# Column maxima by two strided reduces, and PSUM operands in the fourth attention layer, in an eight-layer transformer kernel

## The chip, the cores and the metric

One core of one Trainium2 chip runs the whole kernel in one launch. The time is the device time of that launch in microseconds. The kernel before took 2457.62 us, the median of three runs (2456.78 to 2461.76).

## The reference, cut to what matters

The model has four pairs of a cross-attention layer and a feed-forward layer over 8 batches of 56 queries (width 128), with a context of 1500 positions for each batch. The change touches attention layers 0, 1 and 3. Layers 0 and 1 have 16 heads of 8 channels; layer 1 adds a mask; layer 3 has 16 heads of 64 channels, attends to the 1500 normalized context rows and to the 56 queries themselves (1556 keys), and normalizes the context first.

```
xn   = layernorm(ctx) * ln1_w + ln1_b                      # layer 3 only
s    = einsum('bhqa,bhka->bhqk', q, k) * scale
w    = softmax(s, axis=-1)
out  = einsum('bhqk,bhka->bhqa', w, v) ; out = merge(out) @ Wo
```

## The kernel before, in words

**Units.** Attention works on units of half a batch: 8 heads times 56 queries are 448 columns (`UNIT`), and there are 16 units in a layer. Scores are held transposed, keys on the partitions: 12 chunks of 125 keys (`CH`, `CK`), and in layer 3 a 13th chunk of 56 keys. The scores of a unit lie in `ST` (seen as `SU[partition, buffer, chunk, column]`), two buffers of 13 chunks.

**A slot** (one for each unit u, functions `slot` of every engine) does the softmax of unit u, the weighted sum of unit u-1 and the scores of unit u+1. Four slots are one turn of a loop. The order inside each engine is written out by hand, and semaphores join the engines:

- TensorE multiplies each chunk's scores into one of four PSUM banks (`score`, L605), ScalarE copies each bank to `ST` (`copy_out`, L1097), and VectorE takes the running maximum over the chunks (`chunk_max`, L1386): chunks 0,1 and 2,3 start two accumulators in `ACC`, later chunks go alternately into one of them, and `join_max` (L1403) joins the two. So each unit has 11 `tensor_tensor` instructions of 448 columns in layers 0 and 1, and 12 in layer 3.
- TensorE turns the result (`maxima_turn`, L613), four transposes into PSUM tile `TR`. It waits there both for the chunk maxima of u and for the output of unit u-2, which VectorE makes right behind `join_max` (`output`, L1441). Everything that TensorE does in the slot, the next scores above all, stands behind this wait. The start of this instruction (L617) is called **the turn** in this text.
- VectorE reduces the transposed maxima to one number for each column (`column_max`, L1418) and makes a diagonal of them (`diagonal`, L1409, an instruction of 112 x 448 with `ident` and the small tile as operands); TensorE spreads it over the partitions by a matmul (`maxima_spread`, L621); VectorE subtracts it in three parts (`shift`, L1424), and ScalarE takes the exponentials in place (`exps`, L1101).
- In layer 3, GpSimd adds the exponentials over the chunks (`sums3`), VectorE inverts the sums and makes a second diagonal (`sums`, L1435), and TensorE spreads that too (`sums_spread`, L661) behind the second part of the weighted sum.
- `batch_in` (L1363) stands in the even slots, for the next batch: in layer 0 it takes the context's row statistics; in layer 3 it normalizes the context `NAT` with 12 `tensor_scalar` instructions, each with a row mean and a row factor read from `cmv` and `crs` in SBUF. The transposes of `NAT` on TensorE and GpSimd's `values3` wait for it.

**VectorE's order in a slot:** `column_max`, two shifts, (`sums` in layer 3), the maxima of chunks 0 to 3, the third shift, (`batch_in` of layer 3), the maxima of 4 to 7 (with the residual add of an odd slot among them), (`batch_in` of layer 0), the maxima of the rest, `join_max`, `output`.

SP's queue loads `NAT` for the next batch when its readers are done, GpSimd's queue makes the head-masked queries in layers 0 and 1 (L384) and, in layer 3, keys, values and sums.

Of the kernel before, what the change touches and what calls it, by code (L numbers as in the profile page):

```python
# [12 lines left out]
ALU = mybir.AluOpType  # L13
ACT = mybir.ActivationFunctionType
X_AX = mybir.AxisListType.X
# [71 lines left out]
MARKS = {0: 56, 1: 52, 3: 52}  # L87
# [27 lines left out]
def megakernel(nc, A, scratch, out):  # L115
    ctx = ExitStack()
    with ctx:
# [78 lines left out]
        ST = sb("ST", [128, 2, (CH + 1) * UNIT])  # L196
# [11 lines left out]
        ACC = sb("ACC", [CK, 2, 2, UNIT])  # L208
        rmx = sb("rmx", [PAIR, 4])
# [58 lines left out]
        PM = ctx.enter_context(nc.psum_tensor("PM", [128, 512], F32))  # L268

# [282 lines left out]
        def _(pe):  # L552
# [8 lines left out]
            def unit_pe(layer):  # L561
# [51 lines left out]
                def maxima_turn(u, up):  # L613

                    pe.wait_ge(S(f"chunk_max{layer}"), u + 1)
                    for i in range(4):
                        mm = pe.transpose(TR[0:PAIR, 0, i * CK:(i + 1) * CK],  # L617
                                          ACC[:, up, 0, i * PAIR:(i + 1) * PAIR], ident[0:CK, 0:CK])
# [423 lines left out]
        def _(act):  # L1042
# [16 lines left out]
            def unit_act(layer):  # L1059
# [37 lines left out]
                def copy_out(ring, c, vp):  # L1097
                    o = bank(ring)
                    act.activation(SU[0:size(c), vp, c, :], o[0:size(c), 0:UNIT], ACT.Copy).then_inc(used, 1)  # L1099
# [231 lines left out]
        def _(dve):  # L1331
# [25 lines left out]
            def unit_dve(layer):  # L1357
# [5 lines left out]
                def batch_in(cnt, i, b):  # L1363
# [10 lines left out]
                    if layer == 3:  # L1374
                        dve.wait_ge(S("nat_in3"), 16 * (b + 1))
                        for c in range(CH):
                            ins = dve.tensor_scalar(  # L1377
                                NAT[:, c, :], NAT[:, c, :],
                                cmv[:, bass.ds(b * CH + c, 1), 0:1].rearrange("p a s -> p (a s)"),
                                crs[:, bass.ds(b * CH + c, 1)], ALU.subtract, ALU.mult)  # L1380
                        ins.then_inc(S("cn_ready"), 1)
# [4 lines left out]
                def chunk_max(cnt, ring, c, vp, last):  # L1386

                    _, n = ring.next()
                    if c in (0, 2):
                        return  # L1390
                    dve.wait_ge(used, n)
                    k = size(c)
                    if c in (1, 3):
                        a = c // 2
                        last[a] = cnt.mark(dve.tensor_tensor(ACC[:, vp, a, :], SU[0:CK, vp, c - 1, :],
                                                             SU[0:CK, vp, c, :], ALU.max))
                        return
                    a = c % 2
                    dve.wait_ge(chain, last[a])
                    last[a] = cnt.mark(dve.tensor_tensor(ACC[0:k, vp, a, :], ACC[0:k, vp, a, :],  # L1400
# [360 lines left out]
```

## Time and profile before

| what | value |
|---|---|
| median of three runs | 2457.62 us |
| the profiled execution: its time | 2459.91 us |
| its span, first to last instruction | 2458.2 us |
| TensorE busy | 1968.0 us (80%) |
| VectorE busy | 1796.6 us (73%) |
| ScalarE busy | 1047.3 us (43%) |
| GpSimd busy | 935.9 us (38%) |
| DMA, mean over the span | 20 GB/s |
| mean granted TensorE clock | 0.832 of full |
| chain that ended last | TensorE 45%, VectorE 19%, "issue" 18%, GpSimd 9%, ScalarE 7% |

Read from the top: the profiled execution took 1.71 us more than its span, and 2.29 us more than the median of the runs. No engine is busy throughout, and the DMA queues are nearly idle. The chain of waits, followed back from the last instruction, changes between TensorE and VectorE, so both the amount of work on an engine and the moment at which a result is handed over can set the time. "Issue" is time in which an engine waited for nothing that the profile shows. L-numbers are lines of the kernel.

### The profile page before, as it was taken

The numbers are of one execution on the slowest core, as the hardware profiler recorded it, in microseconds if no ns is written. First come the engines' busy times: TensorE is split into PE (matmuls) and PEld (weight loads), VectorE is DVE, ScalarE is ACT, GpSimd is POOL, SyncE is SP. The second block draws the span as 40 slices with busy tenths as digits, with TensorE's granted clock in tenths as the row PEclk, the third lists the DMA queues.
The fourth block names the chain that finished last, engine by engine and source line by source line (L and its number), as shares of the span: only waits on it lengthen the run. The fifth ranks groups of instructions, "written<-read, shape, count | busy, mean of one in ns | idle before, by whom it ended". The sixth has DMA issues, their size and how long they took to land.

```text
span 2458.2 us, 30876 instructions
## 1 busy us (share of the span) xinstructions
PE 1968.0 (80%) x9904; PEld 1202.4 (49%) x9904; DVE 1796.6 (73%) x2890; ACT 1047.3 (43%) x1534; POOL 935.9 (38%) x382
## 2 busy tenths in 40 slices
PE   5888986799997958777878787777686788888887
PEld 3454545455554436555655555555534344344444
DVE  3877771577675369888989889899522888888872
ACT  4666651566664333433333333333324444434441
POOL 2000300000000036665666666666402656566552
PEclk9999995899997976877667776776577999999997
DMA  2101220000000020000000000000000000000000
GB/s 63 51 26 50 80 57 1 13 26 13 25 25 14 0 66 1 26 0 26 0 26 25 1 25 0 26 0 13 0 3 30 19 13 13 12 9 4 12 0 4
DMA packets 13283, 49.12 MB, mean 20 GB/s; under 512 B 2039, under 2 KB 4904, under 8 KB 13058
## 3 DMA queue, kind: packets, MB, share of 16 engines
q1 hardware_dynamic: 9730, 38.64, 4.7%
q0 software_dynamic: 3456, 9.37, 1.3%
q8 instruction: 38, 0.62, 0.1%
q14 instruction: 59, 0.48, 0.1%
HBM read 41.64 MB, written 6.37 MB: 20 GB/s over the span
## 4 chain that ended last, share of the span: by engine, by line
PE 45%; DVE 19%; issue 18%; POOL 9%; ACT 7%; DVEq 1%; DMA 0%; ACTq 0%; POOLq 0%
PE PS L609 13%; POOL ST L457 5%; DVE ST L1428 4%; POOL ST L461 3%; PE PO L818 3%; DVE m L1562 3%; PE PS L799 3%; DVE VV L1566 3%; DVE NAT L1377 2%; PE PS L968 2%; PE TR L624 2%; PE PS L595 2%; PE PS L601 2%; PE PM L956 2%; PE PO L637 2%
## 5 line engine op out<-in xcount | busy, mean ns | idle before, releaser
L609 PE MATMUL PS<-QP,KTT 128*125 128x448 f32 (+1 forms) x1184 | 529.7, 564 | 33.8 <-ACT ST L1099 32.5
L457 POOL TENSOR_SCALAR ST<-ST,limit 128x1500 f32<-128x1500 f32 x64 | 303.2, 4737 | 316.6 <-DVE limit L1603 275.3
L1104 ACT ACTIVATE ST<-ST 125x1792 f32<-125x1792 f32 x144 | 245.3, 1704 | 373.1 <-DVE ST L1428 370.7
L1562 DVE MAX8 m<-VV 128x8 f32<-128x750 f32 x384 | 347.2, 931 | 15.6
L1099 ACT ACTIVATE ST<-PS 125x448 f32<-125x448 f32 (+1 forms) x592 | 297.5, 549 | 127.1 <-PE PS L609 126.3
L818 PE MATMUL PO<-VV,ST 125*128 125x17 f32 x1536 | 276.4, 324 | 83.4 <-ACT ST L1214 83.4
L1400 DVE TENSOR_TENSOR ACC<-ACC,ST 125x448 f32<-125x448 f32 (+1 forms) x400 | 281.7, 743 | 80.0 <-ACT ST L1099 73.2
L1428 DVE TENSOR_TENSOR ST<-ST,TR 125x1792 f32<-125x1792 f32 x144 | 286.1, 2015 | 64.5 <-PE TR L624 64.5
L609 PEld LDWEIGHTS PS<-QP,KTT 128*125 128x125 f32 (+1 forms) x1184 | 218.1, 192 | 211.4 <-issue 151.4
L818 PEld LDWEIGHTS PO<-VV,ST 125*128 125x128 f32 x1536 | 273.5, 271 | 97.7 <-ACT ST L1214 97.7
L799 PE MATMUL PS<-KTT,QB 128*128 128x500 f32 x384 | 264.5, 846 | 18.1 <-ACT KTT L1180 12.8
L384 POOL TENSOR_TENSOR QP<-QT,hmask 128x896 f32<-128x896 f32 x16 | 29.7, 1860 | 630.2 <-PE PO L642 490.1
L1196 ACT ACTIVATE ST<-ST,nb 128x1500 f32<-128x1500 f32 x64 | 98.9, 1545 | 348.7 <-POOL ST L461 346.3
L1566 DVE MATCH_REPLACE8 VV<-m,VV 128x750 f32<-128x750 f32 x256 | 235.3, 922 | 0.0
L461 POOL TENSOR_TENSOR ST<-ST 128x1500 f32<-128x1500 f32 x64 | 227.1, 3548 | 17.9 <-POOL ST L457 17.9
L811 PE MATMUL TR<-ident,ST 128*125 128x128 f32 x768 | 146.9, 340 | 97.9 <-POOL ST L461 87.6
L811 PEld LDWEIGHTS TR<-ident,ST 128*125 128x125 f32 x768 | 126.1, 239 | 141.5 <-issue 141.5
L524 POOL TENSOR_TENSOR SUB<-SUB,ST 125x896 f32<-125x896 f32 x64 | 140.3, 2193 | 66.8 <-ACT ST L1107 44.6
L799 PEld LDWEIGHTS PS<-KTT,QB 128*128 128x128 f32 x384 | 101.3, 281 | 130.1 <-issue 123.3
L1579 DVE TENSOR_TENSOR VV<-ST 128x750 f32<-128x750 f32 x64 | 120.5, 1883 | 54.6 <-ACT ST L1184 37.1
L1214 ACT ACTIVATE ST<-TR 125x512 f32<-125x512 f32 x192 | 107.4, 595 | 120.2 <-PE TR L811 120.1
L1184 ACT ACTIVATE ST<-PS 128x1500 f32<-128x1500 f32 x64 | 90.2, 1410 | 42.0 <-PE PS L799 41.9
(304 smaller groups left out, 2534.0 us busy)
## 6 DMA issues: line engine op xcount, KB each, us to landing
NAT<-in_ctx SPq DMA_DIRECT2D x24, 750.0 KB
CT<-ctx_transposed SPq DMA_DIRECT2D x16, 750.0 KB, 4.4
ctx_transposed<-CT SPq DMA_DIRECT2D x8, 750.0 KB, 3.4
big<-in_L_ffn_W POOLq DMA_DIRECT2D x2, 2048.0 KB, 12.5
big<-in_L_ffn_We POOLq DMA_DIRECT2D x2, 1024.0 KB, 7.4
ST<-in_L_xattn_Wkv POOLq DMA_DIRECT2D x1, 1024.0 KB, 5.8
wo<-in_L_xattn_Wo POOLq DMA_DIRECT2D x1, 512.0 KB, 12.7
ST<-in_L_xattn_Wq POOLq DMA_DIRECT2D x1, 512.0 KB, 4.0
```

The lines of the kernel that those rows point to most:

```text
L457: pool.tensor_scalar(P[:, j % 2, :], SC[:, j % 2, :], limit[:, j % 2:j % 2 + 1], None, ALU.is_ge).then_inc(S("reached"), 1)
L461: pool.tensor_tensor(P[:, j % 2, :], P[:, j % 2, :], E[:, :], ALU.mult).then_inc(S("p_ready2"), 1)
L609: pe.matmul(o, KTT[:, par, c * CK:c * CK + size(c)], QP[:, par, half * UNIT:(half + 1) * UNIT], start=(layer != 1), stop=True).then_inc(ma ...
L799: mm = pe.matmul(PS[:, n, 0:500], QB[:, 2 * j:2 * j + 2, :], KT[:, n * 500:(n + 1) * 500], start=True, stop=True)
L811: mm = pe.transpose(TR[0:CK, i % 2, n * 128:(n + 1) * 128], P[:, j % 2, c * CK:(c + 1) * CK], ident[:, :])
L818: mm = pe.matmul(PO[:, j * VW:(j + 1) * VW], PT[0:CK, j % 2, c, :], VP[0:CK, 0, c, j, :], start=(c == 0), stop=(c == CH - 1))
L1099: act.activation(SU[0:size(c), vp, c, :], o[0:size(c), 0:UNIT], ACT.Copy).then_inc(used, 1)
L1104: ins = act.activation(w, w, ACT.Exp, scale=SCALES[layer])
L1400: last[a] = cnt.mark(dve.tensor_tensor(ACC[0:k, vp, a, :], ACC[0:k, vp, a, :], SU[0:k, vp, c, :], ALU.max))
L1428: ins = dve.tensor_tensor(w, w, TR[0:CK, 1, 0:UNIT].rearrange("p (a n) -> p a n", a=1) .to_broadcast([CK, 4, UNIT]), ALU.subtract)
L1562: return mark(dve.max(into[:, 8 * r:8 * r + 8], of))
L1566: return mark(dve.match_replace(out=of, in_to_replace=found[:, 8 * r:8 * r + 8], in_values=of, imm_value=LOWEST))
```

## The change

Three things are done.

1. `chunk_max` no longer takes one instruction for each chunk. When chunk 7 has been copied, one `tensor_reduce` takes the maximum over chunks 0 to 7 for all 448 columns and writes it to the slot behind the last chunk (`ST` grows by one chunk for this). When the last chunk has been copied, a second `tensor_reduce` goes over chunks 8 to the last and that extra slot, 5 slots in layers 0 and 1 and 6 in layer 3, and writes `ACC`, which is now one buffer. Both read with the chunk innermost, so that each element lies 448 words from the one before. `join_max` is gone. In layer 3 the rows of chunk 12 beyond the 56 keys are read as well; two memsets ahead of the layer fill them with a very low number, and ScalarE's copy of that chunk waits once for them. In VectorE's order, the third shift now follows the second (and `sums`) directly, the first reduce stands where the maximum of chunk 7 stood, the second where that of the last chunk stood.
2. The small operands of both diagonals (`rmx`, and `rdu` in layer 3) lie in unused columns of PSUM tile `TR`.
3. `batch_in` of layer 3 copies the 12 row means and 12 row factors into unused columns of `TR` and normalizes `NAT` with two instructions of 125 x 1536 (subtract, multiply) whose second operand is the PSUM copy, broadcast.

```diff
--- before.py
+++ after.py
@@ -84,7 +84,9 @@
         return self.base + self.k
 
 
-MARKS = {0: 56, 1: 52, 3: 52}
+MARKS = {0: 20, 1: 16, 3: 16}
+FIRST = 8
+SLOTS = CH + 2
 
 
 class Ring:
@@ -193,7 +195,7 @@
         QT = sb("QT", [D, T])
         QB = sb("QB", [D, NH, HQ])
         QP = sb("QP", [D, 2, NH * NQ])
-        ST = sb("ST", [128, 2, (CH + 1) * UNIT])
+        ST = sb("ST", [128, 2, SLOTS * UNIT])
         SU = ST[:, :, :].rearrange("p u (c n) -> p u c n", n=UNIT)
         flat = ST[:, :, :].rearrange("p u n -> p (u n)")
         RAW = flat[:, 0:11 * D].rearrange("p (n d) -> p n d", d=D)
@@ -205,8 +207,7 @@
         MI = flat[0:NQ, 11 * D:11 * D + NK].bitcast(I32)
         MM = sb("MM", [128, NK], BF16)
         I8 = sb("I8", [128, UNIT], BF16)
-        ACC = sb("ACC", [CK, 2, 2, UNIT])
-        rmx = sb("rmx", [PAIR, 4])
+        ACC = sb("ACC", [CK, UNIT])
         DG = sb("DG", [PAIR, 4, PAIR])
         PSUMS = SUB[0:CK, 0:2, :]
         SUMS = SUB[0:CK, 2, :]
@@ -266,6 +267,11 @@
         TR = ctx.enter_context(nc.psum_tensor("TR", [128, 2, 512], F32))
         PO = ctx.enter_context(nc.psum_tensor("PO", [128, 512], F32))
         PM = ctx.enter_context(nc.psum_tensor("PM", [128, 512], F32))
+
+        RMX = TR[0:PAIR, 0, 504:508]
+        RDU = TR[0:PAIR, 0, 508:512]
+        ROWM = TR[0:CK, 1, UNIT:UNIT + CH]
+        ROWR = TR[0:CK, 1, UNIT + CH:UNIT + 2 * CH]
 
         RAWS = ["L0_ffn_wf", "L0_ffn_uf", "L0_ffn_wi", "L0_ffn_ui", "L0_ffn_wc", "L0_ffn_uc",
                 "L0_ffn_wo", "L0_ffn_uo", "L2_xattn_Wq", "L2_xattn_Wk", "L3_ffn_W"]
@@ -615,7 +621,7 @@
                     pe.wait_ge(S(f"chunk_max{layer}"), u + 1)
                     for i in range(4):
                         mm = pe.transpose(TR[0:PAIR, 0, i * CK:(i + 1) * CK],
-                                          ACC[:, up, 0, i * PAIR:(i + 1) * PAIR], ident[0:CK, 0:CK])
+                                          ACC[:, i * PAIR:(i + 1) * PAIR], ident[0:CK, 0:CK])
                     mm.then_inc(S(f"max_turned{layer}"), 1)
 
                 def maxima_spread(u):
@@ -1096,6 +1102,8 @@
 
                 def copy_out(ring, c, vp):
                     o = bank(ring)
+                    if layer == 3 and c == CH:
+                        act.wait_ge(S("edge_filled"), 2)
                     act.activation(SU[0:size(c), vp, c, :], o[0:size(c), 0:UNIT], ACT.Copy).then_inc(used, 1)
 
                 def exps(u, up, p):
@@ -1372,13 +1380,17 @@
                         dve.wait_ge(chain, cnt.mark(ins))
                         dve.tensor_copy(cmv[:, bass.ds(b * CH, CH), :], cmvb[:, :, :]).then_inc(S("nat_used0"), 1)
                     if layer == 3:
+                        dve.tensor_copy(ROWM, cmv[:, bass.ds(b * CH, CH), 0:1].rearrange("p c a -> p (c a)"))
+                        rows_in = cnt.mark(dve.tensor_copy(ROWR, crs[:, bass.ds(b * CH, CH)]))
                         dve.wait_ge(S("nat_in3"), 16 * (b + 1))
-                        for c in range(CH):
-                            ins = dve.tensor_scalar(
-                                NAT[:, c, :], NAT[:, c, :],
-                                cmv[:, bass.ds(b * CH + c, 1), 0:1].rearrange("p a s -> p (a s)"),
-                                crs[:, bass.ds(b * CH + c, 1)], ALU.subtract, ALU.mult)
-                        ins.then_inc(S("cn_ready"), 1)
+                        dve.wait_ge(chain, rows_in)
+                        dve.wait_ge(chain, cnt.mark(dve.tensor_tensor(
+                            NAT[:, :, :], NAT[:, :, :],
+                            ROWM.rearrange("p (c a) -> p c a", a=1).to_broadcast([CK, CH, D]), ALU.subtract)))
+                        dve.tensor_tensor(
+                            NAT[:, :, :], NAT[:, :, :],
+                            ROWR.rearrange("p (c a) -> p c a", a=1).to_broadcast([CK, CH, D]), ALU.mult)\
+                           .then_inc(S("cn_ready"), 1)
 
                 def size(c):
                     return CK if c < CH else NQ
@@ -1386,25 +1398,17 @@
                 def chunk_max(cnt, ring, c, vp, last):
 
                     _, n = ring.next()
-                    if c in (0, 2):
-                        return
-                    dve.wait_ge(used, n)
-                    k = size(c)
-                    if c in (1, 3):
-                        a = c // 2
-                        last[a] = cnt.mark(dve.tensor_tensor(ACC[:, vp, a, :], SU[0:CK, vp, c - 1, :],
-                                                             SU[0:CK, vp, c, :], ALU.max))
-                        return
-                    a = c % 2
-                    dve.wait_ge(chain, last[a])
-                    last[a] = cnt.mark(dve.tensor_tensor(ACC[0:k, vp, a, :], ACC[0:k, vp, a, :],
-                                                         SU[0:k, vp, c, :], ALU.max))
-
-                def join_max(vp, last):
-                    dve.wait_ge(chain, last[0])
-                    dve.wait_ge(chain, last[1])
-                    dve.tensor_tensor(ACC[:, vp, 0, :], ACC[:, vp, 0, :], ACC[:, vp, 1, :], ALU.max)\
-                       .then_inc(S(f"chunk_max{layer}"), 1)
+                    if c == FIRST - 1:
+                        dve.wait_ge(used, n)
+                        last[0] = cnt.mark(dve.tensor_reduce(
+                            SU[0:CK, vp, chunks, :], SU[0:CK, vp, 0:FIRST, :].rearrange("p c n -> p n c"),
+                            X_AX, ALU.max))
+                    if c == chunks - 1:
+                        dve.wait_ge(used, n)
+                        dve.wait_ge(chain, last[0])
+                        dve.tensor_reduce(
+                            ACC[:, :], SU[0:CK, vp, FIRST:chunks + 1, :].rearrange("p c n -> p n c"),
+                            X_AX, ALU.max).then_inc(S(f"chunk_max{layer}"), 1)
 
                 def diagonal(values, name):
 
@@ -1412,14 +1416,14 @@
                     dve.tensor_tensor(DG[:, :, :],
                                       ident[0:PAIR, 0:PAIR].rearrange("p (a n) -> p a n", a=1)
                                       .to_broadcast([PAIR, 4, PAIR]),
-                                      values[:, :].rearrange("p (j a) -> p j a", a=1).to_broadcast([PAIR, 4, PAIR]),
+                                      values.rearrange("p (j a) -> p j a", a=1).to_broadcast([PAIR, 4, PAIR]),
                                       ALU.mult).then_inc(S(name), 1)
 
                 def column_max(cnt, u):
                     dve.wait_ge(S(f"max_turned{layer}"), u + 1)
                     dve.wait_ge(chain, cnt.mark(dve.tensor_reduce(
-                        rmx[:, :], TR[0:PAIR, 0, 0:4 * CK].rearrange("p (j k) -> p j k", j=4), X_AX, ALU.max)))
-                    diagonal(rmx, f"diag_made{layer}")
+                        RMX, TR[0:PAIR, 0, 0:4 * CK].rearrange("p (j k) -> p j k", j=4), X_AX, ALU.max)))
+                    diagonal(RMX, f"diag_made{layer}")
 
                 def shift(u, up, p):
                     if p == 0:
@@ -1435,8 +1439,8 @@
                 def sums(cnt, u):
 
                     dve.wait_ge(S("sums_turned3"), u + 1 + PRIME)
-                    dve.wait_ge(chain, cnt.mark(dve.reciprocal(rdu[:, :], TR[0:PAIR, 0, 0:4])))
-                    diagonal(rdu, "sums_diag")
+                    dve.wait_ge(chain, cnt.mark(dve.reciprocal(RDU, TR[0:PAIR, 0, 0:4])))
+                    diagonal(RDU, "sums_diag")
 
                 def output(cnt, u, up):
 
@@ -1507,8 +1511,6 @@
                         ring.k += len(early)
                     for c in range(8, chunks):
                         maxima(c)
-                    if not last:
-                        join_max((s + 1) % 2, running)
                     if not first:
                         output(cnt, u - 1, (s - 1) % 2)
                     if prep:
@@ -1520,7 +1522,6 @@
                 running = {}
                 for c in range(chunks):
                     chunk_max(cnt, ring, c, 0, running)
-                join_max(0, running)
                 slot(cnt, ring, 0, 0)
                 slot(cnt, ring, 0, 1)
                 base, n0, turn = n[0] + cnt.k, ahead(layer), per_turn(layer)
@@ -1732,6 +1733,8 @@
             dve.wait_ge(S("cstd_ready"), 1)
             link(dve.reciprocal(crs[:, :], crs[:, :]))
             dve.wait_ge(S("q3_ready"), NH)
+            for up in range(2):
+                dve.memset(SU[0:CK, up, CH, :], LOWEST).then_inc(S("edge_filled"), 1)
             unit_dve(3)
             ln_dve(8, X, XN)
             dve.wait_ge(S("y_last"), 1)
```

## Rows read from the trace of the kernel before

**Rows 1.** Busy time in a stretch (us, and instructions), granted TensorE clock: the fourth attention layer.

```profile
1889.00:2432.00 543.00, 443.33 (x1443) 227.89 (x1443) 429.88 (x444) 220.49 (x323) 316.82 (x152) 0.93 0.03 10
```

**Rows 2.** VectorE by instruction form: count | busy us, mean ns of one | idle before it.

```profile
L1428 DVE TENSOR_TENSOR ST<-ST,TR 125x1792 f32<-125x1792 f32 x144 | 286.1, 2015 | 64.5 <-PE TR L624 64.5
L1400 DVE TENSOR_TENSOR ACC<-ACC,ST 125x448 f32<-125x448 f32 x384 | 270.9, 743 | 79.7 <-ACT ST L1099 72.9
L1377 DVE TENSOR_SCALAR NAT<-NAT,cmv,crs 125x128 f32<-125x128 f32 x96 | 69.2, 790 | 14.7 <-ACT big L1315 14.7
L1406 DVE TENSOR_TENSOR ACC<-ACC 125x448 f32<-125x448 f32 x48 | 60.5, 1260 | 3.3
L1412 DVE TENSOR_TENSOR DG<-ident,rdu 112x448 f32<-112x448 f32 x16 | 35.4, 2211 | 0.5
L1420 DVE TENSOR_REDUCE rmx<-TR 112x4 f32<-112x500 f32 x48 | 32.6, 679 | 59.2 <-PE TR L617 59.2
L1652 DVE TENSOR_SCALAR MM<-ST 56x1500 bf16<-56x1500 int32 x1 | 1.5, 1475 | 8.2 <-POOL sel L371 8.2
```

**Rows 3.** Timeline, first attention layer, an even slot: start us, us, engine and line [idle before].

```profile
223.33 1.87 ACT L1099 ACTIVATE ST<-PS 125x448 f32<-125x448 f32 x4
...
226.52 2.41 DVE L1368 BATCH_NORM_STATS2 cstat<-NAT 125x6 f32<-125x128 f32 x12
...
230.38 2.23 DVE L1400 TENSOR_TENSOR ACC<-ACC,ST 125x448 f32<-125x448 f32 x4
...
230.75 0.54 ACT L1099 ACTIVATE ST<-PS 125x448 f32<-125x448 f32 x1 [0.21 <-PE PS L609]
...
234.05 0.64 PE L617 MATMUL TR<-ident,ACC 125*112 125x125 f32 x4
```

**Rows 4.** Timeline, second attention layer, an even slot.

```profile
634.21 1.87 ACT L1099 ACTIVATE ST<-PS 125x448 f32<-125x448 f32 x4
...
640.43 0.54 ACT L1099 ACTIVATE ST<-PS 125x448 f32<-125x448 f32 x1 [0.40 <-PE PS L609]
...
641.76 0.62 DVE L1406 TENSOR_TENSOR ACC<-ACC 125x448 f32<-125x448 f32 x1
...
642.71 0.23 DVE L1459 TENSOR_TENSOR ZU<-TR,rdv 112x64 f32<-112x64 f32 x1
...
643.73 0.64 PE L617 MATMUL TR<-ident,ACC 125*112 125x125 f32 x4
```

**Rows 5.** Timeline, fourth attention layer, one batch and the next slot's start.

```profile
1994.77 0.54 ACT L1099 ACTIVATE ST<-PS 56x448 f32<-56x448 f32 x1 [0.34 <-PE PS L609]
...
2000.15 4.95 DVE L1406 TENSOR_TENSOR ACC<-ACC 125x448 f32<-125x448 f32 x1
...
2005.77 1.08 PE L617 MATMUL TR<-ident,ACC 125*112 125x125 f32 x4 [6.00 <-DVE QB L1447]
...
2010.37 3.95 DVE L1428 TENSOR_TENSOR ST<-ST,TR 125x1792 f32<-125x1792 f32 x2 [1.51 <-PE TR L624]
...
2032.75 0.54 ACT L1099 ACTIVATE ST<-PS 56x448 f32<-56x448 f32 x1 [0.34 <-PE PS L609]
...
2038.36 0.64 PE L617 MATMUL TR<-ident,ACC 125*112 125x125 f32 x4 [2.44 <-DVE QB L1447]
...
2041.48 3.95 DVE L1428 TENSOR_TENSOR ST<-ST,TR 125x1792 f32<-125x1792 f32 x2 [1.11 <-PE TR L624]
...
2047.93 1.02 PE L664 MATMUL TR<-DG,ones 112*128 112x448 f32 x2 [1.18 <-DVE DG L1412]
```

**Rows 6.** TensorE alone, same layer: first instruction of two other slots.

```profile
1971.60 1.05 PE L617 MATMUL TR<-ident,ACC 125*112 125x125 f32 x4 [2.82 <-DVE QB L1447]
...
2071.03 1.08 PE L617 MATMUL TR<-ident,ACC 125*112 125x125 f32 x4 [6.00 <-DVE QB L1447]
```

**Rows 7.** Granted TensorE clock (column PEclk) behind two of those waits.

```profile
1971.60:1975.00 3.40, 3.40 (x8) 2.16 (x9) 1.30 (x2) 0.00 (x0) 0.00 (x0) 0.51 0.02 5
...
2038.30:2042.00 3.70, 3.64 (x12) 1.90 (x13) 1.82 (x3) 0.00 (x0) 0.00 (x0) 1.00 0.00 0
```

## The prediction

> **What bounds the kernel now.** I read the page's busy shares, then the busy time by stage, the groups of VectorE, and then the timeline of single slots, since the shares hide the point. The reader is to look at one place in every slot: the turn, the instruction of TensorE that waits for the chunk maxima and for the output of the unit before last.
>
> In layers 0 and 1 TensorE is full and comes to the turn without a wait: in [rows 3, 4] the turns at 234.05 and 643.73 carry no idle time, and VectorE's output ends just ahead of it, in layer 1 at 642.71 + 0.23 = 642.94. So nothing is to be won there on VectorE, and a handover later than 0.8 us costs time. In layer 3 it is the reverse. VectorE is busy 430 of 543 us, close to TensorE's 443 [rows 1], and TensorE stands 6.00 and 2.44 us ahead of the turns [rows 5]. What holds VectorE there is seen in [rows 2]: the join lasts 1260 ns in the mean and once 4.95 us [rows 5], the normalizing instruction of 128 columns 790 ns, the second diagonal 2211 ns, while 448 columns alone are worth 0.62 us [rows 4]. These have two operands in SBUF and run beside GpSimd's sums; the shifts, with one operand in PSUM, do four times the columns in 2015 ns.
>
> **The price of the strided reduce.** This decides. No reduce over SBUF with far steps is in the trace. Low bound: the two forms that read PSUM in order, 1792 elements in 2015 ns and 500 in 679 ns [rows 2], give (2015 - 679) / 1292 = 1.034 ns an element and 0.16 us fixed. I know no reason for less. High bound: the only VectorE instruction whose neighbouring elements lie far apart is L1652, which reads the mask in steps of 12 words: 1475 ns for 1500 elements [rows 2]. One element at a time would take 1500 x 1.034 + 162 = 1713 ns, so it reads two streams, 750 elements each, at (1475 - 162) / 750 = 1.75 ns a read; with no fixed part 1.97. The reduce has one stream, with a step at every read, so I take 1.75, from the one row with such reads.
>
> | | 1.034 ns | 1.75 ns |
> |---|---|---|
> | first, 8 x 448 = 3584 | 3.87 us | 6.43 us |
> | second, 5 x 448 = 2240 | 2.48 | 4.08 |
> | second in layer 3, 2688 | 2.94 | 4.87 |
>
> The Trainium skill, page "Vector Engine (DVE) Microarchitecture Reference", section "Measured stream behaviour on trn2", says that a port keeps its full rate only while neighbouring elements come in pairs of adjacent words, and gives 1.73 ns for one source that hops at every element; by that the sum below would be some 4 us less than with 1.75. L1652 agrees with it.
>
> **Layer 1.** Chunk 7 is copied at 634.21 + 1.87 = 636.08, chunk 11 at 640.97; join to end of output is 642.94 - 642.38 = 0.56 us [rows 4]. New, at 1.75: 636.08 + 6.43 = 642.51, + 4.08 = 646.59, + 0.56 = 647.15, against the turn at 643.73: 3.4 us late. At 1.034 the first reduce is over at 639.95, and 640.97 + 2.48 + 0.56 = 644.01: 0.3 late. Behind the turn stand the scores of the next unit, so ScalarE's copies, the next reduces and the next turn shift with it; nothing gives it back. 16 turns: +54 or +5 us.
>
> **Layer 0.** The slots without statistics I cost like layer 1. In the 7 slots with them, they take 230.38 - 226.52 = 3.86 us and now stand between the two reduces. Chunk 7 is copied at 223.33 + 1.87 = 225.20 [rows 3]: 225.20 + 6.43 + 3.86 + 4.08 + 0.56 = 240.13, 6.1 us behind the turn at 234.05; at 1.034, 235.97, 1.9 late. Together 7 x 6.1 + 9 x 3.4 = +73, or 7 x 1.9 + 9 x 0.3 = +16. The load of `NAT` on SP's queue leaves later by the same few microseconds and is wanted two slots later: nothing. The third shift comes earlier in all layers, but ScalarE takes it up only behind its copies: nothing.
>
> **Layer 3.** The pair of slots from 2005.77 to 2071.03 is 65.3 us [rows 5, 6]. Odd slot: the diagonal from PSUM costs what a PSUM instruction of 448 costs, 0.62 us, so the 1.18 us that TensorE waits for the second diagonal [rows 5] go. Turn to first shift took 4.60 us behind the wait of 6.00 and 3.12 behind that of 2.44 [rows 5]; with the long wait gone, 1.48 go. Chunk 12 was copied 27.5 us behind the turn (2033.29 - 2005.77), now 24.9 (1.48 and 1.18 less). Then 4.87 or 2.94, and 0.62 for the output: 30.4 or 28.4. Even slot: normalizing is two instructions of 1536 at 0.16 + 1.59 = 1.75 us and two small copies, each under the 0.68 of the 500-element reduce, about 4.0 instead of 12 x 0.79 = 9.5 [rows 2]. It is done long before chunk 12, which was copied at 1995.31, 23.7 behind the turn at 1971.60 [rows 5, 6], now 21.0, for the same two reasons. VectorE: 21.0 + 4.87 + 0.62 = 26.5, or 24.6, where TensorE's own queue (transposes, first weighted part) ends near 25.0. Pair: 56.9 or 53.4, so 8.4 or 11.9 saved, seven times: -59 or -83. At the start two memsets of 448 (0.3 to 0.6 each) stand on the path, and the first turn is 6 or 1.6 later: +7 or +2.5. GpSimd is not the next bound: 317 of 543 us busy [rows 1], and it is freed of the same contention. Layer 3: -52 or -80.
>
> That a reduce, with one SBUF input, escapes GpSimd is shown by no row; the Trainium skill, page "SBUF — State Buffer", section "Who interferes with whom", states that tensor_reduce never contends.
>
> **The clock.** After the wait of 2.82 us the granted clock was 0.51, half of 2.4 GHz; after 2.44 it stayed at 1.00 [rows 5 to 7]. At 1.75 TensorE gets waits of 6.1 (7 times: 7 x 1.48 = 10 us) and of about 3.2 to 3.4 before 32 other turns (25 in layers 0 and 1, 7 in layer 3), between the rows; I take half of them: 32 x 0.74 = 24. Bounds: none of the 34, or 58.
>
> **The sum.** At 1.75: 73 + 54 - 52 + 34 = +109. Against the profiled execution's 2459.9 that is 2569, and 2.3 less for the median: **2567 us**. At 1.034: 16 + 5 - 80 = -59, 2399.
>
> **The rivals.**
> *The stride is free* (0.39). L1652 reads on two streams at once; its 1.75 may be the price of two streams that disturb each other, 1.14 reads per ns together, more than the 0.97 that one reduce asks. It also writes 1500 elements, the reduce 448. Then 2399: faster, all of it from layer 3. The price decides: 134 us lie between the two sums without the clock, 187 us for each ns, so the sign turns at 1.034 + 59 / 187 = 1.35 ns. The same section of the skill has an exception that speaks for this rival: a single read stream that alternates between two regions, one word written for two read, kept the full rate; by it the time would be the 2399.
> *Between* (0.05): a price near 1.35, 2445 to 2470.
> *Worse* (0.10): 1.97 ns (+0.22 x 187 = +41) or every clock loss (+24): 2590 to 2632.
> *Layer 3 gains less*: with a low price, TensorE waits for GpSimd's sums instead, and half of the 80 are kept: 2437. Within the 0.39.
>
> **How the numbers follow.** Forecast case 0.46; its own range 2530 to 2600. Faster 0.42, same 0.03, slower 0.55; 0.2% (5 us) is what a measurement of this kernel can tell from no change. Both signs hold much, so the range spans both: 2385 to 2610.
>
> **What would show it.** The mean of the reduces over `ST`: 6.4 and 4.1 us, or 3.9 and 2.5. In layer 1, idle time ahead of L617, put down to VectorE, of 3 us in each slot, and each pair of slots 6.8 us longer. In layer 3, no second diagonal over 0.7 us, two NAT instructions of 1.75, pairs of 54 to 57. Wrong I am if the reduces are under 1.35 ns an element, or if the waits in layers 0 and 1 are not there.

## The result and the profile after

The changed kernel takes **2610.69 us** (median of 3 runs, 2609.32 to 2612.34) against 2457.62: ratio 1.062 [1.060, 1.064], 153 us slower. The forecast was 2567: the direction and most of the mechanisms came out, the forecast loss is 44 us too small, and the measured time lies 0.7 us above the upper end of the range. Its profiled execution has a span of 2607.6 us against 2458.2.

VectorE by instruction form in the kernel after, as in [rows 2] (count | busy us, mean ns of one | idle before it):

```profile
L1403 DVE TENSOR_REDUCE ST<-ST 125x448 f32<-125x3584 f32 x48 | 308.2, 6420 | 146.1 <-ACT ST L1107 146.1
L1432 DVE TENSOR_TENSOR ST<-ST,TR 125x1792 f32<-125x1792 f32 x144 | 283.7, 2017 | 117.2 <-PE TR L630 117.2
L1409 DVE TENSOR_REDUCE ACC<-ST 125x448 f32<-125x2240 f32 x32 | 127.0, 3969 | 1.4
L1409 DVE TENSOR_REDUCE ACC<-ST 125x448 f32<-125x2688 f32 x16 | 76.6, 4785 | 16.8 <-ACT ST L1107 16.6
L1416 DVE TENSOR_TENSOR DG<-ident,TR 112x448 f32<-112x448 f32 x64 | 39.7, 621 | 2.2
L1387 DVE TENSOR_TENSOR NAT<-NAT,TR 125x1536 f32<-125x1536 f32 x8 | 14.0, 1754 | 0.4
```

Read the means first. The reduces take 6.42, 3.97 and 4.79 us, forecast 6.43, 4.08 and 4.87. No diagonal is longer than 0.62 us, where [rows 2] had 2211 ns for the second one, and normalizing is two instructions of 1.75 us. The price per strided read is (6420 - 162) / 3584 = 1.75 ns, the one that L1652 had shown in [rows 2]. This agrees with the pairs rule of the Trainium skill, "Vector Engine (DVE) Microarchitecture Reference", "Measured stream behaviour on trn2"; its exception for a stream that alternates between two regions does not reach this reduce, which goes over eight.

Timeline of the kernel after in layer 1 (start us, us, engine and line [idle before]). [rows 4] show the same stretch before, there of an even slot, here of an odd one; the waits of the two kinds differ by less than 0.1 us in this kernel (3.41 and 3.35):

```profile
721.04 6.44 DVE L1403 TENSOR_REDUCE ST<-ST 125x448 f32<-125x3584 f32 x1 [2.20 <-ACT ST L1107]
727.51 4.01 DVE L1409 TENSOR_REDUCE ACC<-ST 125x448 f32<-125x2240 f32 x1
...
731.84 0.22 DVE L1463 TENSOR_TENSOR ZU<-TR,rdv 112x64 f32<-112x64 f32 x1
...
732.20 1.08 PE L623 MATMUL TR<-ident,ACC 125*112 125x125 f32 x4 [3.35 <-DVE ZU L1463]
...
738.36 2.02 DVE L1432 TENSOR_TENSOR ST<-ST,TR 125x1792 f32<-125x1792 f32 x1 [3.71 <-PE TR L630]
```

The turn (L623, formerly L617) now waits 3.35 us for VectorE: forecast 3.4. Look also at its duration. Four transposes took 0.64 us in [rows 4] and take 1.08 us here. And from the turn to the first shift 6.16 us pass.

The same in layer 0, first a turn with context statistics ahead of it (as in [rows 3]) and then the next one, without them, and in layer 3 (as in [rows 5]):

```profile
249.32 1.08 PE L623 MATMUL TR<-ident,ACC 125*112 125x125 f32 x4 [5.90 <-DVE ZU L1463]
...
254.20 5.88 DVE L1432 TENSOR_TENSOR ST<-ST,TR 125x1792 f32<-125x1792 f32 x3 [2.43 <-PE TR L630]
...
274.58 1.08 PE L623 MATMUL TR<-ident,ACC 125*112 125x125 f32 x4 [3.92 <-DVE ZU L1463]
...
280.18 2.02 DVE L1432 TENSOR_TENSOR ST<-ST,TR 125x1792 f32<-125x1792 f32 x1 [3.14 <-PE TR L630]
```
```profile
2167.57 0.64 PE L623 MATMUL TR<-ident,ACC 125*112 125x125 f32 x4 [2.82 <-DVE QB L1451]
...
2195.49 0.63 PE L623 MATMUL TR<-ident,ACC 125*112 125x125 f32 x4 [1.77 <-DVE QB L1451]
...
2225.72 0.64 PE L623 MATMUL TR<-ident,ACC 125*112 125x125 f32 x4 [2.90 <-DVE QB L1451]
```

In layer 3 the pair of slots is 2225.72 - 2167.57 = 58.2 us (65.3 before, 56.9 forecast). The long wait of 6.00 is gone. Busy time in a stretch, with the granted clock as the third column from the end, of layers 0, 1 and 3 in the kernel after:

```profile
29.00:484.00 455.00, 330.93 (x2424) 185.57 (x2424) 318.66 (x369) 217.63 (x346) 34.72 (x39) 0.86 0.12 39
547.00:936.00 389.00, 311.86 (x2209) 180.87 (x2209) 263.20 (x143) 186.91 (x292) 13.47 (x8) 0.90 0.05 16
2082.00:2580.70 498.70, 439.55 (x1441) 228.17 (x1440) 354.87 (x218) 214.47 (x322) 268.72 (x152) 0.94 0.03 11
```

The three layers taken from the first to the last of their 16 turns, worked out from the timelines, for all kernels of this text. What a kernel loses ahead of the first turn of a layer is not in it:

| us, first to last turn | layer 0 | layer 1 | layer 3 |
|---|---|---|---|
| before | 303.1 | 301.8 | 484.8 |
| after | 404.8 | 381.8 | 432.2 |
| e1, reduces of neighbours | 327.5 | 311.8 | 389.2 |
| e5, after with a warm TensorE | 380.4 | 358.6 | 432.2 |
| e3, PSUM operands alone | 303.1 | 301.9 | 483.3 |
| e4, reduces alone | 404.8 | 381.8 | 494.4 |
| e6, reduces in layer 3 only | 303.9 | 301.9 | 432.2 |
| e9, wide maxima in layer 3 | 306.2 | 301.9 | 500.8 |
| e10, chunks interleaved in layer 3 | 303.1 | 301.9 | 528.5 |
| e11, pairs interleaved in layer 3 | 303.9 | 301.8 | 393.8 |
| e12, e9 with short sums | 303.0 | 301.8 | 425.7 |
| e8, e1 with a step of two | 327.2 | 310.7 | 389.3 |
| e7, e1 with a step of four | 409.1 | 396.7 | 445.9 |
| e2, after with misplaced fillers | 473.4 | 420.1 | 432.2 |

### The profile page after: what moved, and what is told of

Its sections match the earlier page's. It is cut to its first block, busy times and chain, and to the rows that moved or that the text cites. A ratio compares the mean times of both kernels' runs of the same rounds, so it can differ in the third digit from the quotient of the medians.

```text
span 2607.6 us, 29597 instructions
## 1 busy us (share of the span) xinstructions
PE 2017.1 (77%) x9904; PEld 1231.7 (47%) x9904; DVE 1858.4 (71%) x2380; ACT 1040.0 (40%) x1534; POOL 884.7 (34%) x382
## 4 chain that ended last, share of the span: by engine, by line
PE 40%; DVE 22%; issue 20%; POOL 9%; ACT 8%; DMA 0%; DVEq 0%; ACTq 0%; POOLq 0%
PE PS L615 12%; DVE ST L1403 7%; POOL ST L463 5%; POOL ST L467 3%; ACT ST L1107 3%; PE PO L824 3%; DVE ST L1432 3%; DVE m L1563 3%; PE PS L805 2%; PE PM L643 2%; DVE VV L1567 2%; PE PO L643 2%; PE TR L630 2%; PE PS L974 2%; PE TR L623 2%
## 5 line engine op out<-in xcount | busy, mean ns | idle before, releaser
L615 PE MATMUL PS<-QP,KTT 128*125 128x448 f32 (+1 forms) x1184 | 568.1, 599 | 31.8 <-ACT ST L1107 30.4
L1403 DVE TENSOR_REDUCE ST<-ST 125x448 f32<-125x3584 f32 x48 | 308.2, 6420 | 146.1 <-ACT ST L1107 146.1
L463 POOL TENSOR_SCALAR ST<-ST,limit 128x1500 f32<-128x1500 f32 x64 | 303.0, 4734 | 316.9 <-DVE limit L1604 268.7
L615 PEld LDWEIGHTS PS<-QP,KTT 128*125 128x125 f32 (+1 forms) x1184 | 233.5, 206 | 222.6 <-issue 161.9
L1409 DVE TENSOR_REDUCE ACC<-ST 125x448 f32<-125x2240 f32 (+1 forms) x48 | 203.6, 4241 | 18.2 <-ACT ST L1107 16.6
L623 PE MATMUL TR<-ident,ACC 125*112 125x125 f32 x192 | 44.5, 376 | 191.3 <-DVE ZU L1463 119.2
L1580 DVE TENSOR_TENSOR VV<-ST 128x750 f32<-128x750 f32 x64 | 135.9, 2124 | 39.1 <-ACT ST L1192 37.1
```

Source lines behind the costliest of these rows:

```text
L463: pool.tensor_scalar(P[:, j % 2, :], SC[:, j % 2, :], limit[:, j % 2:j % 2 + 1], None, ALU.is_ge).then_inc(S("reached"), 1)
L615: pe.matmul(o, KTT[:, par, c * CK:c * CK + size(c)], QP[:, par, half * UNIT:(half + 1) * UNIT], start=(layer != 1), stop=True).then_inc(ma ...
L1403: last[0] = cnt.mark(dve.tensor_reduce(SU[0:CK, vp, chunks, :], SU[0:CK, vp, 0:FIRST, :].rearrange("p c n -> p n c"), X_AX, ALU.max))
```

## The experiments

Layers 0 and 1 lose 101.7 and 80.0 us, layer 3 wins 52.6. The theory at this point: the price and the waits are as forecast, and what is missing is the clock, which now falls at nearly every turn of layers 0 and 1 (in 29 of the 32 the way from turn to first shift is over 0.3 us longer than 3.12 or 3.31, the usual time before). The rivals: the reduce's price is not that of its step, or the extra time is a wait of another kind.

**e1: the same reduces over neighbouring words** (the maxima are those of other elements).

```
+def NEAR(ap, k, step):
+    return ap.rearrange("p (a c s) -> p a s c", c=k, s=step)
-   SU[0:CK, vp, 0:FIRST, :].rearrange("p c n -> p n c"),
+   NEAR(ST[0:CK, vp, 0:FIRST * UNIT], FIRST, 1),
```

> The changed kernel, but both reduces take groups of 8 (or 5, 6) neighbouring words, as many elements as before; the maxima are then of other elements than the reference's, nothing else differs. Theory (the step of 448 words sets the price): the first reduce falls from 6.42 to about 3.9 us, the second from 3.97 to 2.5 us, the waits ahead of the turn in layers 0 and 1 fall to 2 us or less, and the time comes to about 2400 (2385 to 2420). Rival (a reduce over SBUF costs 1.75 ns an element whatever its step): the reduces keep 6.4 and 4.0 us and the time stays at 2610.

2405.61 us, ratio 0.979 [0.978, 0.981]: 205 us between two kernels that differ only in where the reduces read.

```profile
L1411 DVE TENSOR_REDUCE ST<-ST 125x448 f32<-125x3584 f32 x48 | 186.5, 3885 | 146.2 <-ACT ST L1115 146.2
L1417 DVE TENSOR_REDUCE ACC<-ST 125x448 f32<-125x2240 f32 x32 | 79.5, 2486 | 19.5 <-ACT ST L1115 19.1
```

These are the two prices of the prediction's low branch (3.87 and 2.48 us), and its time of 2399 is near. The step of the reads makes the difference.

**e8 and e7: a step of two and of four words.**

> The same with every second word. Theory: 6.4 us and 2611 us again, since a pair of neighbours is split already. Rival: at this distance still 3.9 us for the first reduce, and about 2406 us.

> The changed kernel with reduces that read every fourth word in place of every 448th (the same number of elements, so maxima of other elements). Theory (the price is that of any read whose neighbours do not lie side by side): 6.4 us for the first reduce, as at 448 words, and the time stays at 2611 us (2600 to 2620). Rival (the price grows with the distance): between 3.9 and 6.4 us, and a time between 2406 and 2611.

One run of each: 2401.53 us with a step of two, 2641.97 with four. First reduce of e8, then of e7:

```profile
L1411 DVE TENSOR_REDUCE ST<-ST 125x448 f32<-125x3584 f32 x48 | 186.5, 3885 | 144.0 <-ACT ST L1115 144.0
```
```profile
L1411 DVE TENSOR_REDUCE ST<-ST 125x448 f32<-125x3584 f32 x48 | 319.7, 6660 | 146.5 <-ACT ST L1115 146.5
```

Both expectations missed in a useful way. Two words apart cost nothing (my theory said 6.4), four apart cost (6660 - 162) / 3584 = 1.81 ns, more than the 1.75 at 448, and 2642 us where 2600 to 2620 were expected. So in these rows the price does not begin with the first gap, and it is not larger at 448 words than at four.

**e2: filler matmuls to keep TensorE's clock up, first attempt.**

```
 def maxima_turn(u, up):
+    if layer < 3 and not (isinstance(u, int) and u == 0):
+        pe.wait_ge(S(f"shifted{layer}"), 3 * u)
+        for _ in range((4, 6)[up] if layer == 0 else 3):
+            pe.matmul(TR[0:CK, 1, 0:UNIT], ones[0:PAIR, 0:CK], QT[0:PAIR, 0:UNIT], start=True, stop=True)
     pe.wait_ge(S(f"chunk_max{layer}"), u + 1)
```

> The changed kernel with three to six matmuls of 448 columns that nobody reads, in layers 0 and 1, between the first weighted part and the wait ahead of the turn (4 and 6 in layer 0, 3 in layer 1; about 0.75 us each), where TensorE stands idle for 3.4 to 5.9 us. Theory (the part of the loss that I undercounted is the clock granted behind these waits): turn to first shift goes back from 4.9 to 6.1 us to 3.1 to 3.3, a pair of slots from 54.5 to about 50.3 in layer 0 and from 51.2 to about 47.5 in layer 1, in all 7 x 4.2 + 7 x 3.7 = 55 us less: about 2555. Rival (the 40 us lie in VectorE's order, not in the clock): within 5 us of 2610.

2710.85 us, ratio 1.103 [1.101, 1.105]: 100 us slower still where 55 us less were expected. The timeline shows the fault, which is in the experiment:

```profile
272.26 0.22 DVE L1468 TENSOR_TENSOR ZU<-TR,rdv 112x64 f32<-112x64 f32 x1
...
272.62 6.87 PE L624 MATMUL TR<-QT,ones 112*125 112x448 f32 x12 [5.88 <-DVE ZU L1468]
...
279.32 0.59 PE L628 MATMUL TR<-ident,ACC 125*112 125x125 f32 x4
...
282.40 3.95 DVE L1437 TENSOR_TENSOR ST<-ST,TR 125x1792 f32<-125x1792 f32 x2 [1.11 <-PE TR L635]
```

The fillers stand behind the idle time of 5.88 us, not in it. `slot` waits for the previous output ahead of `maxima_turn`, and my fillers came after that wait: 6.87 us were added to the path. But behind them turn to shift is 282.40 - 279.32 = 3.08 us.

**e5: the fillers ahead of that wait.** They end before the output is there.

```
     part(0)
     if not drain:
         if not first:
+            if layer < 3:
+                pe.wait_ge(S(f"shifted{layer}"), 3 * u)
+                for _ in range((4, 6)[s % 2] if layer == 0 else 4):
+                    pe.matmul(...)
             pe.wait_ge(out_made, u - 1 + PRIME)
```

> The changed kernel with 448-column filler matmuls again (layer 0: 4 or 6, layer 1: 4), this time ahead of TensorE's wait for the previous output, so that they fall into its idle time. Nothing else is touched. Theory (the clock is what layers 0 and 1 lost beyond the reduces, 109 + 86 against 73 + 54, so 68 us): the turns start at 2.4 GHz, the way from turn to first shift goes from 4.9 and 5.6 us (layer 0) and 6.1 us (layer 1) back to about 3.2, and the time to 2545 us (2530 to 2570). Rival (the extra time is a wait of another kind, and the clock only goes with it): the turns are warm and the time stays within 15 us of 2611. Second rival: the fillers end after the output is there and add more than they give: above 2611.

2561.51 us, ratio 1.043 [1.041, 1.044], 49 us below the changed kernel, with more work in it:

```profile
257.13 3.27 PE L724 MATMUL TR<-QT,ones 112*125 112x448 f32 x8
...
261.19 0.64 PE L623 MATMUL TR<-ident,ACC 125*112 125x125 f32 x4 [0.78 <-DVE ZU L1468]
...
264.31 5.88 DVE L1437 TENSOR_TENSOR ST<-ST,TR 125x1792 f32<-125x1792 f32 x3 [1.11 <-PE TR L630]
```

Eight instructions fill the idle time, the turn takes 0.64 us, and turn to shift is 3.12 instead of 4.88 and 5.60. Windows over 29 to 440 and 530 to 900 us show a granted clock of 0.97 and 0.98, against 0.86 and 0.90 above. The time is inside the expected range, though the 68 us of its theory were too many. Over all 32 turns of layers 0 and 1 the ways from turn to shift were 58.5 us longer than at 3.12 and 3.31 each, and in e5 5.4 us. That is 53 us less and accounts for the 49. So the clock is worth at least 49 us in layers 0 and 1.

**e3 and e4: the two halves of the change.** e3 has the running maxima of before, with the diagonals' and the row statistics' operands in PSUM; e4 has the reduces, with both in SBUF as before.

```
e3: -    rmx[:, :], TR[0:PAIR, 0, 0:4 * CK]...        +    RMX, TR[0:PAIR, 0, 0:4 * CK]...
    -    twelve tensor_scalar on NAT                  +    two tensor_tensor with ROWM, ROWR
e4: the two reduces of the change, and            RMX = rmx[:, :]; RDU = rdu[:, :]; twelve tensor_scalar
```

> The kernel before with only the second and third part of the change: diagonals and row statistics read from PSUM, the running maxima by tensor_tensor kept. Theory: layers 0 and 1 as before; in layer 3 the normalization is 4 instead of 9 us, the wait of 1.18 for each second diagonal goes, and the clock stays up: about 9 us for each of 7 pairs, 60 in all, 2398 (2385 to 2415). Rival (in layer 3 the gain comes from the reduces, which escape GpSimd; running maxima with two SBUF operands only wait for it at another place): 2435 to 2450, with running maxima and join still over 1 us each.

> The changed kernel with the diagonals and the row statistics of before (SBUF operands, twelve normalizing instructions): the reduces alone. Theory: layers 0 and 1 as in the changed kernel; in layer 3 the third shift and the normalization come 1.7 and 5 us later, the first reduce starts behind them and the turn of each odd slot with it: 6 to 8 us for each of 7 pairs, so 2655 (2640 to 2670). Rival (layer 3 waits for chunk 12 anyhow, so that the two parts hardly matter there): under 2625.

e3: 2456.37 us, ratio 1.000 [0.999, 1.001]; it missed the expected 2398 by 58 us and lies above its rival's 2435 to 2450 too. e4: 2669.22, ratio 1.086 [1.084, 1.088], inside its range. The PSUM operands are worth 2669 - 2611 = 58 us beside reduces and nothing beside the running maxima. Timeline of layer 3, first in the kernel before and then in e3:

```profile
1995.13 4.89 DVE L1400 TENSOR_TENSOR ACC<-ACC,ST 125x448 f32<-125x448 f32 x9
...
2001.21 3.41 POOL L506 TENSOR_TENSOR VV<-NAT,w1B 125x1536 f32<-125x1536 f32 x1
```

```profile
1987.72 16.40 DVE L1409 TENSOR_TENSOR ACC<-ACC,ST 125x448 f32<-125x448 f32 x9
...
1994.32 3.42 POOL L511 TENSOR_TENSOR VV<-NAT,w1B 125x1536 f32<-125x1536 f32 x1
1997.82 3.68 POOL L515 TENSOR_TENSOR VV<-VV,b1B 125x1536 f32<-125x1536 f32 x1
...
2005.53 1.08 PE L622 MATMUL TR<-ident,ACC 125*112 125x125 f32 x4 [9.15 <-DVE QB L1456]
```

Normalizing ended earlier, so GpSimd started its two instructions for the values some 7 us earlier, and they fell beside the running maxima: nine of these take 16.40 us where nine took 4.89 before. The join, 4.95 us in [rows 5], is back at 0.62, and yet the wait ahead of the odd turn is 9.15 us where [rows 5] had 6.00. The wait moved instead of going.

**e6: the change in layer 3 only.**

```
-MARKS = {0: 20, 1: 16, 3: 16}
+MARKS = {0: 56, 1: 52, 3: 16}
+    if layer < 3:
+        ... the running maxima of before, joined at the end
```

> Layers 0 and 1 with the twelve running maxima of before, layer 3 as in the change (two reduces, operands in PSUM). Theory: the layers are independent, so the time is that of before less what layer 3 gained between the two traces (541.9 to 496.7, 45 us): 2412 us (2406 to 2420), ratio 0.982. Rival (part of layer 3's gain comes from what the other layers leave behind or from the join and row copies being missing elsewhere, or PSUM diagonals cost in layers 0 and 1): above 2425.

2413.12 us (2413.05 to 2413.72), ratio 0.982 [0.981, 0.984]: 1 us from the expected 2412. The layers add up, and this beats both kernels.

**e9: no strided reads in layer 3 and fewer, wider instructions.**

```
+    if c == 7:
+        wide(ACC[:, :, :], SU[0:CK, vp, 0:4, :], SU[0:CK, vp, 4:8, :])
+        wide(ACC[:, 0:2, :], ACC[:, 0:2, :], ACC[:, 2:4, :])
+    if c in (9, 11):
+        wide(ACC[:, 0:2, :], ACC[:, 0:2, :], SU[0:CK, vp, c - 1:c + 1, :])
     ... then 448 columns, then the edge
```

> Layers 0 and 1 as in e6; in layer 3 the two reduces give way to six tensor_tensor maxima over neighbouring words: chunks 0 to 3 with 4 to 7 (1,792 elements), then halves of 896, then 448. VectorE's work for a unit, by 2.02 us for 1,792 elements and 0.64 us for 448: 2.0 + 3 x 1.05 + 2 x 0.63 = 6.4 us in place of 11.2, as short as the reduces of e1 (3.9 + 2.95), whose layer 3 took 389.3 us from first to last turn against 432.2. Theory (the price of reading 448 words apart is what is left to gain): pairs of slots of 53 us instead of 58.2, time 2370 us (2362 to 2385). Rival (operands that both lie in SBUF wait for GpSimd, as in e3, where 448 elements took 917 us/1000 in the mean): the six take 8 us or more, pairs of 57 us or more, time 2400 us or above.

2475.01 us, ratio 1.007 [1.006, 1.009]: 62 us slower than e6 where 43 us less were expected; the rival had said 2400 or above. VectorE by form, layer 3 of e9:

```profile
L1421 DVE TENSOR_TENSOR ACC<-ACC,ST 125x896 f32<-125x896 f32 x32 | 70.8, 2213 | 17.0 <-ACT ST L1107 15.5
L1421 DVE TENSOR_TENSOR ACC<-ACC 125x448 f32<-125x448 f32 x16 | 47.4, 2961 | 0.6
```

448 columns take 2.96 us, where 0.62 is enough alone [rows 4].

**e12: the same with GpSimd's sums cut short.** It leaves the row sums out.

```
-   pool.tensor_tensor(PSUMS[:, :, :], PSUMS[:, :, :], SU[0:CK, up, c:c + 2, :], ALU.add)
+   pool.tensor_tensor(PSUMS[:, :, 0:2], PSUMS[:, :, 0:2], SU[0:CK, up, c:c + 2, 0:2], ALU.add)
```

> e9 with GpSimd's sums in layer 3 cut from 448 and 896 columns to 2 and 2 x 2 (so the row sums, and with them the output of layer 3, are left out of the computation; GpSimd's two instructions of 1,536 for the values stay). VectorE's instructions are those of e9. Theory (in e3 and e9 VectorE's instructions with both operands in SBUF wait while GpSimd works): 896 columns take 1.1 us in the mean instead of 2.1 to 2.2, 448 columns 0.63 instead of 2.96, the idle time of 9.1 us ahead of the odd turns goes, and the time is 2365 us (2350 to 2385). Rival (they are long for another reason, as ScalarE's or TensorE's reads of the same tile): the means stay above 2 us and the time above 2440.

2401.99 us, ratio 0.977 [0.976, 0.979], 73 us below e9 though VectorE's instructions are the same. VectorE by form, layer 3 of e12:

```profile
L1422 DVE TENSOR_TENSOR ACC<-ACC,ST 125x896 f32<-125x896 f32 x32 | 71.1, 2221 | 33.1 <-ACT ST L1108 32.5
L1422 DVE TENSOR_TENSOR ACC<-ACC 125x448 f32<-125x448 f32 x16 | 13.5, 845 | 0.5
```

The 448 columns fell from 2.96 to 0.85 us. The first form kept its mean, against the theory's 1.1 us; the mean hides two sorts of slots. Timeline, one slot with GpSimd's value instructions, and the next without:

```profile
1983.35 3.45 POOL L513 TENSOR_TENSOR VV<-NAT,w1B 125x1536 f32<-125x1536 f32 x1
1983.79 8.19 DVE L1422 TENSOR_TENSOR ACC<-ACC,ST 125x896 f32<-125x896 f32 x2 [1.44 <-ACT ST L1108]
1986.87 4.16 POOL L517 TENSOR_TENSOR VV<-VV,b1B 125x1536 f32<-125x1536 f32 x1
...
2018.61 1.09 DVE L1422 TENSOR_TENSOR ACC<-ACC,ST 125x896 f32<-125x896 f32 x1 [2.59 <-ACT ST L1108]
2020.11 1.09 DVE L1422 TENSOR_TENSOR ACC<-ACC,ST 125x896 f32<-125x896 f32 x1 [0.41 <-ACT ST L1108]
```

The same two instructions take 8.19 us beside GpSimd and 2.18 without it. Their mean is made by the slots with GpSimd's two value instructions, which are still there. In those slots TensorE still waits 4.0 to 4.1 us ahead of the turn, and this is the likely reason why the time stayed above the expected 2350 to 2385; no run leaves the value instructions out. This is also why the strided reduce pays in layer 3: it is slow, but its first one takes 6.43 us in e6 beside the same sums, and the mean over all layers of the kernel after is 6.42. The Trainium skill, page "SBUF — State Buffer", section "Who interferes with whom", has this rule: two SBUF inputs contend with a GpSimd instruction that reads SBUF, a reduce never does. The runs agree, with 2.96 against 0.62 us for 448 columns and 6.43 against 6.42 us for the reduce.

**e10 and e11: a layout in which layer 3's reduce reads neighbours.** e10 makes the chunk the inner index; e11 interleaves pairs of chunks and reduces over both axes. Both leave layers 0 and 1 as in e6, and both make the two memsets of the edge wait for GpSimd's `v3_ready`.

```
e10: +SN = ST[:, :, :].rearrange("p u (n c) -> p u c n", c=SLOTS)
e11: +SP = ST[:, :, :].rearrange("p u (a n b) -> p u a n b", n=UNIT, b=2)
     +SP[0:CK, vp, 0:FIRST // 2, :, :].rearrange("p a n b -> p n a b"), mybir.AxisListType.XY
```

> As e6, but in layer 3 the scores lie with the fourteen slots of chunks as the inner index, so that the reduces read neighbours, while ScalarE's copies out, TensorE's reads and GpSimd's sums go in steps of 14 words. Theory (the distance costs VectorE's reduces alone): reduces 3.9 and 2.95 us, time 2370 us (2360 to 2385). Rival (the distance comes back at another reader or writer: copies above 0.54 us, weighing matmuls longer, shifts above 2.02 us, GpSimd's sums longer): the reduces are as short, and the time is above 2413.

> As e6, but in layer 3 chunks lie in interleaved pairs (chunk, query, chunk of the pair): the reduces read two neighbours and then go 896 words on, ScalarE's copies out, TensorE's reads and GpSimd's last sum go in steps of two words, and shifts, exponentials and GpSimd's other sums stay over neighbouring words. Theory (a step of two words costs a reader or writer nothing, as for the reduces of e8, and neighbours in pairs are enough for a reduce): reduces 3.9 and 2.95 us, copies 0.55 us, weighing matmuls 0.55 us, time 2370 us (2362 to 2385). First rival (the price hangs on every jump of 896 words): reduces above 5 us, and a time between 2385 and 2413. Second rival (the step of two costs the copies or the weighing matmuls, which step 14 took from 0.55 to 0.97 and 0.94 us in e10): above 2413.

e10: 2521.93 us, ratio 1.026 [1.024, 1.027]. e11: **2370.74 us** (2369.11 to 2371.27), ratio 0.965 [0.963, 0.966], the fastest of all. Groups of layer 3, e10 and then e11:

```profile
L1108 ACT ACTIVATE ST<-PS 125x448 f32<-125x448 f32 x191 | 157.8, 970 | 100.5 <-PE PS L616 100.5
L644 PE MATMUL PO<-ST,VV 125*128 125x448 f32 x174 | 137.0, 942 | 0.0
L1422 DVE TENSOR_REDUCE ST<-ST 125x448 f32<-125x3584 f32 x16 | 62.2, 3889 | 51.5 <-ACT ST L1108 51.5
```
```profile
L1114 ACT ACTIVATE ST<-PS 125x448 f32<-125x448 f32 x191 | 102.3, 582 | 69.8 <-PE PS L622 69.8
L650 PE MATMUL PO<-ST,VV 125*128 125x448 f32 x192 | 82.0, 569 | 0.0
L1426 DVE TENSOR_REDUCE ST<-ST 125x448 f32<-125x3584 f32 x16 | 62.1, 3883 | 29.3 <-ACT ST L1114 29.3
```

The reduce is at 3.9 us in both. With a step of 14 words the copies took 0.97 us and the weighing matmuls 0.94, against 0.55 and 0.56 in e6: the price had moved to ScalarE and TensorE, and TensorE is the bound: behind the first turn of the layer it never waits ahead of a turn (0.0 us in 15 of 16), and the layer is 96 us longer than in e6. With a step of two words they take 0.58 and 0.57. The reads of e11 jump 896 words after each pair, and that costs nothing.

## Why the prediction was right in direction and too small

Right, as measured: the price (1.75 ns, forecast 1.75); the idle time ahead of the turns in layer 1 (3.35 to 3.44 us, forecast 3.4) and in layer 0's slots with statistics (5.9, forecast 6.1); layer 3 with pairs of 58.2 us (56.9), no second diagonal above 0.62 us and TensorE waiting 2.8 and 1.8 us; and the prices of the low branch (e1).

Two of these hits owe something to luck. The time of the low branch (2406, forecast 2399) is right because two misses cancel: with the wait ahead of the first turn counted in, layers 0 and 1 of e1 lost 27.9 + 12.3 = 40 us where 16 + 5 were forecast, and layer 3 gained 95.5 instead of 80. And the price of 1.75 was right at a step of 448 for a reason that was too wide ("a step at every read"): e8 steps at every read and pays 1.04.

The 44 us that are missing lie here:

| term | forecast | measured | from |
|---|---|---|---|
| layers 0 and 1, the waits themselves | 73 + 54 = 127 | 148 | e5: 2561.5 - 2456.9 = 104.6, and e6's 43.8 of layer 3 added |
| layers 0 and 1, the clock | 10 + 25 x 0.74 = 29 | 49 | after less e5: 2610.7 - 2561.5 |
| layer 3 with its clock | -52 + 7 x 0.74 = -47 | -44 | e6: 2413.1 - 2456.9 |

**The clock and the waits** were the terms that failed, by 20 and 21 us. For the clock I took the price of a cold turn from layer 3 (1.48 us) and gave the half of it to 25 of the 32 turns. But in layer 0 every one of the 16 turns took the cold 1.05 to 1.08 us, and in layer 1 nine took 0.93 to 1.08; the way to the first shift was longer by 1.2 to 2.5 us in each slot of layer 0 (4.88 - 3.12 = 1.8 and 5.60 - 3.12 = 2.5 in the slots shown), and by up to 3.0 us in 13 slots of layer 1. The wait of 3.92 us is of a size that [rows 5, 6] did not show: I had 2.44 (warm) and 2.82 (cold) and chose the middle between them for 3.4, although 2.82 was the nearer row. The length of the wait alone does not decide it either: in layer 1 a wait of 3.36 us was followed by 3.31 us from turn to shift, and one of 3.41 by 6.07. The upper bound in the text (58 for every loss) would have given 24 more.

**The waits** in layers 0 and 1 are up to 21 us larger than 127. The turns of e5 against those of before show where some 16 of them are, and each time I had counted 3.4. The first turn of each layer comes 6.4 us later. The second turn of layer 1 comes another 6.9 later. And in layer 0 seven of the slots without statistics add 4.0 to 5.7 us each, 30 in all. With statistics 5.1 to 7.0 are added (8.2 once), around the forecast 6.1, and in layer 1 the pairs of e5 are 47.8 us long, 7.1 more than before, by the forecast 6.8. Why layer 0's slots without statistics cost more than those of layer 1, like which I costed them, no run shows; and since e5's fillers may cost something themselves, its 49 is a lower bound for the clock and 148 an upper one for the waits.

**Layer 3** was mis-sized by 3 us, its clock by more: ahead of each of the seven pairs' first turn TensorE waits 2.8 to 2.9 us, and each time turn to first shift takes 4.6 us, so all seven pay the 1.5 us of which I counted half. That GpSimd was the cause of the long instructions was argued from means; e9 and e12 show it. That the PSUM operands gain nothing without the reduces (e3) is not in the prediction, and the expectation of e3 gave them 60 us.

Of the rivals, "the stride is free" is refuted by e1 against after, and "worse" has the measured time in its range. Its second half, every clock loss, came close for the clock (29 + 18.5 = 47.5 us in layers 0 and 1, measured 49), but alone it gives 2591; the rest are the waits. Its first half, 1.97 ns, is refuted by the 1.75.

## What to carry to other kernels

Price a change of access order by its step and per engine, and look for the layout in which each engine reads pairs or steps of two. Here keeping the reduces out of layers 0 and 1, where TensorE comes to the turn without a wait, turned a loss of 153 us into a gain of 44 (e6), and the layout made it 87 (e11). A handover that becomes late on an engine that was full costs its wait and the engine's clock: take the price of the nearest longer wait in the trace, for every turn, not a half. And where the instructions of two engines hold each other up, as in e9 and e12, an operation that is slower alone can be the faster one; ask of each gain whether the next instructions of the same kind simply wait in its place, as in e3.

## What the runs showed of the hardware

A reduce with a step of two words runs at (3885 - 162) / 3584 = 1.04 ns an element, with four words at 1.81, with 448 at 1.75 to 1.70, and in pairs of neighbours 896 words apart at 1.04. The Trainium skill, "Vector Engine (DVE) Microarchitecture Reference", "Measured stream behaviour on trn2", asks for adjacent words in pairs; e8 reads every second word at the full rate, so here the measurement is the wider rule. Writes by ScalarE from PSUM and TensorE's moving reads took 0.58 and 0.57 us for 448 columns at a step of two, 0.97 and 0.94 at fourteen, 0.55 and 0.56 at one. VectorE's shift with one operand in PSUM took 2.02 us in all of these kernels, GpSimd or not.
